# Two-layer decoder: the causal mask of the gated attention split between TensorE and GpSimd, and the closing of the expert layer in parts

## What was changed

The mask is written in two levels. Rows 96 to 127 of the tile of running sums now hold, for each group of four query rows, a one; the same rows of the selecting tile hold 1e30 for the keys behind that group. So one bf16 product gives running sum and coarse mask together. What lies above the diagonal inside a group of four is set to zero by GpSimd behind the exponential. The selecting tiles are filled by GpSimd, two pairs ahead, and the two half products of the chunk decay become one full one. The closing is spread over three steps, and the transposes, the softplus, the running sums and the splits of the weights move to other steps.

```diff
             def d_decays(g):
+                pe.wait_ge(sem("d_sl"), g + 1)
                 out = take(pe, 0, sem("d_el"), g + 1)
-                for hh in range(2):
-                    m = mm(out[hh * DH:(hh + 1) * DH, :], sel[:, 2 * p + hh:2 * p + hh + 1].to_broadcast([P, DH]),
-                           lsel_b[b % 2], start=True, stop=True)
-                m.then_inc(sem("d_lp"), 1)
+                mm(out[:, :], selE[g % 2][:, :], lsel_b[b % 2], start=True, stop=True).then_inc(sem("d_lp"), 1)

             def d_decay_to(g, hh):
                 out = take(pe, 1 - hh, sem("d_dm"), 2 * g + hh + 1)
-                mm(out[:, :], sel[:, 2 * p + hh:2 * p + hh + 1].to_broadcast([P, P]), lsel_b[b % 2],
-                   start=True, stop=False)
-                mm(out[:, :], ident_b[:, :], mask[:, :], start=False, stop=True).then_inc(sem("d_la"), 1)
+                mm(out[:, :], selM[2 * (g % 2) + hh][:, :], lsel_b[g // 8 % 2], start=True, stop=True).then_inc(sem("d_la"), 1)
...
             # VectorE, d_at: scores times decay
-                    dve.wait_ge(sem("d_dm"), 2 * g + hh + 1)
+                    dve.wait_ge(sem("d_mk"), 2 * g + hh + 1)
...
             # GpSimd, phase_d (selE, selM and rows 96 to 127 of lselD are set once ahead of it)
+                def pick(g):
+                    for hh in range(2):
+                        h = 2 * (g % 8) + hh
+                        i = G.tensor_copy(selM[2 * (g % 2) + hh][0:3 * 32, :], sel[0:3 * 32, h:h + 1].to_broadcast([3 * 32, P]))
+                    p = 2 * (g % 8)
+                    G.tensor_copy(selE[g % 2][0:3 * 32, :].rearrange("k (h d) -> k h d", h=2),
+                                  sel[0:3 * 32, p:p + 2].unsqueeze(2).to_broadcast([3 * 32, 2, DH])).then_inc(sem("d_sl"), 1)
+                pick(0)
+                pick(1)
                 for g in range(32):
+                    for hh in range(2):
+                        pool.wait_ge(sem("d_dm"), 2 * g + hh + 1)
+                        dm = v3(dmD[g % 2][:, hh * S:(hh + 1) * S], NT)
+                        G.affine_select(dm, dm, [[0, NT], [1, P]], ALU.is_ge, zero, base=0, channel_multiplier=-1)\
+                            .then_inc(sem("d_mk"), 1)
+                    if g + 2 < 32:
+                        pick(g + 2)
                     pool.wait_ge(sem("d_silu"), 2 * g + 1)
...
             # the order of the steps, on the engines that they concern
+        SPLITS_AT = {0: (3,), 1: (4,), 2: (5, 6), 3: (7,)}     # before: two a step from step 0
+        ALPHA_AT = (4, 2, 2)                                   # before: 2 (PE d_alpha, DVE d_z, ACT d_softplus)
+        SUMS_AT = (5, 4, 4)                                    # before: 4 (PE d_sums, DVE d_lsel, ACT d_kdec)
-                    if g in (1, 5, 9):
+                    if g in (3, 7, 11):
                         turn_x(PC + g // 4 + 1)
-                    if g in (0, 4, 8):
-                        close_x(MOE[2], g // 4 + 1)
+                    if g < 12:
+                        close_step(MOE[2], g // 4 + 1, g % 4)  # 0: sum, 1: statistics, 2: normalization
                     if g < 32:
                         d_at(g)
                         d_kd(g)
+                        if b + 1 < NB and s == ALPHA_AT[b] + 1:
+                            d_sp(b + 1)                        # before: right behind d_z, in the same step
```

More of the change, by code:

```diff
@@ L73 @@
           "tri": (520, 584), "tile": (584, 584 + TILES0), "slot": (584 + TILES0, 584 + 2 * TILES0),
-          "sel": (662, 678), "mask": (678, 1190)}
-NCONSTS = 1190
-NKEPT = 662
+          "sel": (662, 678)}
+NCONSTS = 678
+NKEPT = NCONSTS
 def decoder(nc, T):
@@ L109, in decoder @@
         cst = sb("cst", [P, NKEPT])
-        mask = sb("mask", [P, S], BF16)
-        ident_b = sb("ident_b", [P, P], BF16)
+        selM = [sb(f"selM{i}", [P, P], BF16) for i in range(4)]
+        selE = [sb(f"selE{i}", [P, P], BF16) for i in range(2)]
         sel = sb("sel", [P, H], BF16)
@@ L183, in decoder @@
         assert a <= WORK, a
-        masks_in = work[:, end_a + 8:end_a + 8 + NCONSTS - NKEPT]
         xgM, a = carve(0, XW, NX)
@@ L299, in decoder @@
         dve_chain, act_chain, pool_chain = sem("dve_chain"), sem("act_chain"), sem("pool_chain")
-        dma_in = {k: sem("dma_" + k) for k in ("x0", "x", "small", "masks", "late", "woA",
+        dma_in = {k: sem("dma_" + k) for k in ("x0", "x", "small", "late", "woA",
                                                "A", "B", "D", "E", "zero", "wC", "wF", "out")}
@@ L793, in d_decays @@
                     pe.wait_ge(sem("d_lsel"), b + 1)
+                pe.wait_ge(sem("d_sl"), g + 1)
                 out = take(pe, 0, sem("d_el"), g + 1)
-                for hh in range(2):
-                    m = mm(out[hh * DH:(hh + 1) * DH, :], sel[:, 2 * p + hh:2 * p + hh + 1].to_broadcast([P, DH]),
-                           lsel_b[b % 2], start=True, stop=True)
-                m.then_inc(sem("d_lp"), 1)
+                mm(out[:, :], selE[g % 2][:, :], lsel_b[b % 2], start=True, stop=True).then_inc(sem("d_lp"), 1)
             def d_decay_to(g, hh):
-                b, p = g // 8, g % 8
                 out = take(pe, 1 - hh, sem("d_dm"), 2 * g + hh + 1)
-                mm(out[:, :], sel[:, 2 * p + hh:2 * p + hh + 1].to_broadcast([P, P]), lsel_b[b % 2],
-                   start=True, stop=False)
-                mm(out[:, :], ident_b[:, :], mask[:, :], start=False, stop=True).then_inc(sem("d_la"), 1)
+                mm(out[:, :], selM[2 * (g % 2) + hh][:, :], lsel_b[g // 8 % 2], start=True, stop=True).then_inc(sem("d_la"), 1)
             def d_proj(g, i):
@@ L874, in phase_d @@
                 d_alpha(0)
-                for t in range(NT):
+                for t in (0, 1):
                     d_v(0, 0, t)
                 d_sums(0)
+                for t in (2, 3):
+                    d_v(0, 0, t)
                 d_proj(0, 0)
@@ L916, in phase_d @@
                         if b + 1 < NB:
-                            if s == 2:
+                            if s == ALPHA_AT[b]:
                                 d_alpha(b + 1)
-                            if s == 4:
+                            if s == SUMS_AT[b]:
                                 d_sums(b + 1)
@@ L1017, in _ @@
             act.dma_start(W0[:, 1024:2048], T["L0_attn_Wk"]).then_inc(dma_in["A"], 16)
-            act.dma_start(masks_in, T["consts"][:, NKEPT:NCONSTS]).then_inc(dma_in["masks"], 16)
             loaded(act, "small", DMA_COUNT["small"])
@@ L1404, in _ @@
             loaded(dve, "small", DMA_COUNT["small"])
-            loaded(dve, "masks")
+            loaded(dve, "small", DMA_COUNT["small"])
             V.tensor_scalar(x_ext[:, :, D + 1], const("slot")[:, 0:NB * NT], 2.0, None, ALU.mult)
-            V.tensor_copy(ident_b[:, :], ident)
-            V.tensor_copy(sel[:, :], const("sel", masks_in, NKEPT))
-            V.tensor_copy(mask[:, :], const("mask", masks_in, NKEPT)).then_inc(consts_ready, 1)
+            V.tensor_copy(sel[:, :], const("sel")).then_inc(consts_ready, 1)
             NU = NB * UNITS
@@ L1674, in close_x, with close_step, close_sum @@
             def close_x(m_, b):
+                close_sum(m_, b)
+                ln_stats(res)
+                ln_apply(res, x_all[:, 4 * b:4 * b + 4, :]).then_inc(x_ready, 1)
+            def close_step(m_, b, part):
+                if part == 0:
+                    close_sum(m_, b)
+                elif part == 1:
+                    ln_stats(res)
+                    ln_rstd()
+                elif part == 2:
+                    ln_apply(res, x_all[:, 4 * b:4 * b + 4, :], rstd=False).then_inc(x_ready, 1)
+            def close_sum(m_, b):
                 x = x_all[:, 4 * b:4 * b + 4, :]
@@ L1688, in close_x @@
                         link(i)
-                ln_stats(res)
-                ln_apply(res, x).then_inc(x_ready, 1)
             def d_split_x(b):
@@ L1851, in phase_d @@
                         d_kd(g)
-                    for i in range(3 + 2 * g, min(5 + 2 * g, len(D_SPLITS))):
+                        if b + 1 < NB and s == ALPHA_AT[b] + 1:
+                            d_sp(b + 1)
+                    for i in SPLITS_AT.get(g, ()):
                         d_split_w(i)
@@ L1871, in phase_d @@
                         if b + 1 < NB:
-                            if s == 2:
+                            if s == ALPHA_AT[b]:
                                 d_z(b + 1)
-                                d_sp(b + 1)
-                            if s == 4:
+                            if s == SUMS_AT[b]:
                                 d_lsel(b + 1)
@@ L1986, in phase_d @@
                 enter(pool, 3)
-                G.memset(lselD, 0.0).then_inc(sem("d_zero"), 1)
-                for g in range(32):
+                group = lselD.bitcast(BF16)[3 * 32:P, :]
+                link(G.memset(lselD[0:3 * 32, :], 0.0))
+                link(G.memset(group, 1.0))
+                zero = pool.to_reg(0.0)
```

(15 more changed lines are left out.)

## The program it belongs to

```python
q = silu(x @ Wq); k = silu(x @ Wk); v = x @ Wv           # per head
log_alpha = -softplus(x @ Wa + ba)                       # one number per row and head
cum = cumsum(log_alpha, axis=rows)
diff = cum[:, :, :, None] - cum[:, :, None, :]
decay = exp(where(causal, diff, -inf))
o = ((q @ k.T) * decay) @ v
o = groupnorm(o) * gn_w + gn_b
out = (o * sigmoid(x @ Wg)) @ Wo
```

## The kernel as it stood

| what | value |
|---|---|
| time, median of 3 runs | 1575.19 us (1573.14 to 1575.98) |
| the profiled execution: its time | 1560.23 us |
| its span in the trace | 1558.1 us |
| mean granted clock of TensorE | 0.923 |
| busy: PE, DVE, ACT, POOL | 82%, 53%, 54%, 32% |
| share of the chain that ended last: PE, DVE, issue, ACT | 65%, 17%, 7%, 6% |

### Its profile

How to read it: one execution, slowest core, us unless ns; L and a number is a source line. 1 busy time by engine, 2 the same in 40 slices (tenths; PEclk the granted TensorE clock), 3 DMA queues, 4 the chain that set the end, 5 groups by cost and what they waited for, 6 DMA issues and landing times.

```text
span 1558.1 us, 22556 instructions
## 1 busy us (share of the span) xinstructions
PE 1278.9 (82%) x6903; PEld 740.6 (48%) x6934; DVE 829.2 (53%) x2634; ACT 834.6 (54%) x1893; POOL 492.1 (32%) x463
## 2 busy tenths in 40 slices
PE   5999999999999997977655957788889887787552
PEld 2434434443343335544424954566666664444342
DVE  3543454354443436467742347676677766466535
ACT  4777677667767734545322535465465663344122
POOL 2555455545545521221433430010111010221332
PEclk9999999999999999998786988899999998898676
DMA  7235322220000000000025841000000000000053
GB/s 214 56 73 86 62 56 56 56 79 1 1 1 1 1 1 0 1 1 1 14 95 152 244 125 41 1 2 1 1 1 1 1 2 1 28 1 1 21 150 107
DMA packets 77700, 67.55 MB, mean 43 GB/s; under 512 B 5040, under 2 KB 68656, under 8 KB 77328
## 3 DMA queue, kind: packets, MB, share of 16 engines
q1 hardware_dynamic: 73488, 57.69, 15.1%
q0 software_dynamic: 3520, 7.27, 1.3%
q10 hardware_dynamic: 576, 1.16, 0.2%
HBM read 37.69 MB, written 28.41 MB: 42 GB/s over the span
## 4 chain that ended last, share of the span: by engine, by line
PE 65%; DVE 17%; issue 7%; ACT 6%; SPq 2%; DMA 1%; POOL 1%; ACTq 0%; POOLq 0%; DVEq 0%
PE bank L551 8%; PE bank L533 7%; PE bank L541 7%; PE bank L480 6%; PE bank L656 3%; PE bank L523 3%; PE bank L613 3%; PE bank L721 3%; PE bank L627 3%; PE bank L729 2%; PE bank L859 2%; PE bank L827 2%; PE bank L642 2%; DVE work L1391 2%; PE bank L816 1%
## 5 line engine op out<-in xcount | busy, mean ns | idle before, releaser
L1915 POOL TENSOR_TENSOR work<-work 128x512 f32<-128x512 f32 x256 | 266.1, 1040 | 271.5 <-DVE work L1399 271.5
L997 ACT ACTIVATE work<-bank,work 128x512 f32<-128x512 f32 x256 | 176.5, 689 | 116.9 <-DVE work L1391 116.9
L1391 DVE TENSOR_REDUCE work<-bank 128x1 f32<-128x512 f32 x256 | 176.5, 690 | 77.7 <-PE bank L533 77.4
L541 PEld LDWEIGHTS bank<-cst,work 128*128 128x128 f32 x1024 | 110.5, 140 | 163.8 <-issue 105.0
L541 PE MATMUL bank<-cst,work 128*128 128x128 f32 x1024 | 159.7, 283 | 6.3 <-ACT work L1005 6.0
L1399 DVE RECIPROCAL work<-work 128x1 f32<-128x1 f32 x256 | 41.9, 164 | 223.1 <-ACT work L997 222.7
L1005 ACT ACTIVATE work<-bank 128x512 f32<-128x512 f32 x256 | 152.6, 597 | 0.5 <-PE bank L541 0.5
L533 PE MATMUL bank<-work 64*128 64x512 f32 x512 | 144.5, 641 | 3.4 <-ACT work L997 3.4
L1993 POOL TENSOR_TENSOR work<-work 128x512 f32<-128x512 f32 x32 | 40.8, 1275 | 329.1 <-PE bank L859 288.2
L551 PE MATMUL bank<-work 128*64 128x512 f32 x512 | 137.4, 617 | 0.7 <-ACT work L1005 0.7
L1955 POOL TENSOR_TENSOR work<-work 128x1232 f32<-128x1232 f32 (+1 forms) x32 | 55.5, 1734 | 254.6 <-DVE work L1472 254.6
(11 more groups left out here) (241 smaller groups left out, 2429.8 us busy)
## 6 DMA issues: line engine op xcount, KB each, us to landing
xs<-gat SPq DMA_DIRECT2D x18, 1040.0 KB, 11.4
W<-in_w SPq DMA_DIRECT2D x30, 322.0 KB, 3.2
W<-in_w SPq DMA_DIRECT2D x23, 193.0 KB, 2.3
work<-xs SPq DMA_DIRECT2D x62, 65.0 KB, 3.0
gat<-yt SPq DMA_DIRECT2D x12, 256.0 KB, 3.1
work<-in_w SPq DMA_DIRECT2D x9, 322.0 KB
W<-in_v SPq DMA_DIRECT2D x1, 2048.0 KB, 11.3
x_ext<-in_x SPq DMA_DIRECT2D x4, 256.0 KB, 8.4
```

The costliest lines, as they stand in the source:

```text
L541: m = nc.tensor.transpose(out[:, k * P:(k + 1) * P], pA[u % 5][:, k * P:(k + 1) * P], ident)
L997: A(pA[u % 5], bank[u % 3][:, :], ACT.Exp, bias=nmax[:, u % 8:u % 8 + 1], accum_out=rsum[0][:, u % 8:u % 8 + 1]).then_inc(sem("a_e"), 1)
L1391: V.tensor_reduce(nmax[:, u % 8:u % 8 + 1], bank[u % 3][:, :], AX, ALU.max, negate=True)\
L1915: G.tensor_tensor(pA[u % 5], pA[u % 5], rsum[1][:, u % 8:u % 8 + 1].to_broadcast([P, S]), ALU.mult)\
```

## Forecast, written ahead of the run

The prediction took TensorE, with short passages over VectorE, to bound the gated attention. From 1575 us it took 18 for products, 10 for closings and 3 for softplus, and gave back 3 for GpSimd: 1547 us, range 1530 to 1564.

## On the chip

Run time stayed within half a per cent, down by 0.17%.

The kernel after took 1572.73 us (median of 17 runs, 1566.72 to 1574.63), the kernel before, in 17 runs beside it, 1574.34 us. The ratio is 0.9983, with a 95% interval of 0.9975 to 0.9992: 2.7 us faster (the two medians are 1.6 us apart), where 28 us were forecast, and outside the range of 1530 to 1564 us. The profiled execution of after took 1571.91 us, with a span of 1570.2 us and a mean granted clock of 0.915.

The account below looks back on a forecast made before the run.

Parts of the forecast that it names:

- 18 from the products that go: Gated attention: two mask products removed and two half products made one per pair, 0.56 us, over 32 pairs 18 us.
- 13 from the moved closings and softplus: TensorE stalls in gated attention: closings in parts save 10 of 19 us excess, later softplus 3 us.
- 3 given back to GpSimd: Gated attention: 3 us lost to traffic of GpSimd's selects and copies beside VectorE and to waits in some periods.
- a stretch with TensorE busy 36.4 of 40 us: Gated attention at full clock: the chain of waits stays on TensorE, so matmul time that goes there is time that ends.
- the forecast's term for one pair: Gated attention, per pair of heads: 0.22 + 0.22 us for two mask products, 0.12 for the joined product, 0.56 us.
- The slack between the exponentials and the products that read them: Gated attention: 7.8 us between a pair's exponentials and their product, enough for two selects of 2.5 us together.
- the way to slower in which GpSimd sets the period: Gated attention: selects and copies cost 2 us each, GpSimd needs 11.3 us a pair, about 1617 us; slower had chance 0.07.
- the constants at the start: Kernel start: constants no longer loaded were not waited for by TensorE, so they give nothing.
- the direction: Whole kernel: faster, with chance 0.87, against 0.06 for the same and 0.07 for slower.

## Looking back

### Why the prediction was wrong

It forecast 28 us less: 18 from the products that go, 13 from the moved closings and softplus, 3 given back to GpSimd. A step here is the time from the group statistics of one pair to those of the next, steps 3 to 33; the lead-in is what lies ahead of them, from GpSimd's clearing of the tile of running sums. Traces are compared with the second one of the kernel before, which spans 1569.3 us; its time of 1571.5 us lies among those of the other runs of that kernel. Measured were 2.7 us (ratio 0.9983, interval 0.9975 to 0.9992).

**The main cause: TensorE's time isn't the stage's time.** The forecast read a stretch with TensorE busy 36.4 of 40 us as bound by it, and said that matmul time that goes there is time that ends. That step failed. The busy time fell much as forecast, by 16.8 us over the stage, and the stage by 6.1. With the 14 us of products put back, each decay product written twice, the kernel was only 0.2% or 3 us slower than the kernel after. In a trace with the new masks alone, the 31 steps are 9.1 us shorter in place of 18: 14 of them are shorter by about 0.6 us, which was the forecast's term for one pair. Others end on VectorE or ScalarE: the removed products stood ahead of a place where TensorE waits for the silu, for an exponential or for a bank, and the wait took up what the products gave. In step 24 TensorE's busy time fell from 10.06 to 9.33 us, its wait for VectorE's silu grew from 0.37 to 1.02, and the step took 11.18 and 11.17.

**What idling costs.** In steps 17 and 25 TensorE, busy 4.07 us of the 6.3 ahead of the products that end the step, where it had been busy 4.72, was granted 0.64 of its clock over them, the mean of a fall to 1.2 GHz, where it had been 1.00 (2.4 GHz). They took 4.7 us in place of 3.1, and the steps 11.0 in place of 9.5. The Trainium skill says of this clock, on the page "TensorE: Matmul & The Clock Gate" (What's actually happening): "the default state is throttled, and activity releases the throttle"; these rows agree, with 0.64 behind 4.07 us of work and 1.00 behind 4.72. With the score products of those steps written twice they took 9.5 us again, but the step behind each then took 11.0 in place of 9.4, so that over both nothing was won. With four times the scores in step 10 the products that end it ran at 1.00 in place of 0.50 and it took 12.8 us in place of 15.9, while the step ahead of it took 10.6 in place of 9.0. What decides a single fall stays open: in the kernel with each decay product twice, one of two steps with the same instructions fell and the other didn't. Over the whole kernel the median granted clock of the runs was 0.915 after and 0.922 to 0.924 before; with the new masks alone it was 0.917, with the new order alone 0.925, with each decay product twice 0.924 and without GpSimd's selects 0.923. So the lower clock came with the new masks, and it went both when products were put back and when the selects were left out.

**The closings of the expert layer: 13 us forecast, with the softplus, for stalls that mostly moved.** Steps 5 and 9 fell from 18.6 and 15.3 us to 12.9 and 9.0; steps 6 and 10 rose from 8.3 and 10.1 to 15.3 and 15.9. The statistics of the closing fall into a step in which VectorE has four gated products or the next running sums, so a wait of up to 4.6 us stands there, in step 10 with a clock of 0.50 behind it. The new order alone, with the old masks, was 0.23% or 3.6 us faster (interval 0.12 to 0.33%); in the traces its lead-in is 2.5 us shorter, the steps 0.6. On top of the new masks it cost 2.0 us in the traces: 388.3 us against 386.3 from GpSimd's clearing to the last statistics.

**GpSimd: 3 us allowed, more found, in another way.** The slack between the exponentials and the products that read them held: no product waited for a select, and the way to slower in which GpSimd sets the period didn't come about (two selects of 0.64 us and copies of about 0.33). But with the selects left out, and the fillings of the selecting tiles behind the first two pairs, the kernel's ratio to before was 0.9946 in place of 0.9983, some 6 us. In the traces lead-in and steps together are 7.9 us shorter so, 4.9 of it in the lead-in, where the weights are split and which had grown by 3.3 us with the masks alone. There VectorE's instructions on SBUF tiles stretched beside GpSimd's: a subtraction of 0.69 us took 2.38, and VectorE was busy 40.7 us in place of 37.9 without the selects. In step 10 two small instructions of the closing took 0.61 and 0.60 us beside the selects, 0.16 without them. The Trainium skill has this, on the page "SBUF — State Buffer" (SBUF: two separate sides), of the ports that VectorE and GpSimd share: "The shared pair is an **exclusive lock**, not a bandwidth split"; the trace agrees, as GpSimd's copies and its product ended 1.84 us behind the subtraction's start, and the subtraction took 1.69 us longer than alone. Without the selects the granted clock of the lead-in was 0.82 in place of 0.71; what belongs to the clock and what to VectorE isn't separated.

**What held:** the size of the term per pair (0.56 us forecast, 0.64 in the plain steps), the constants at the start (the last exponential of the first attention starts at 545.2 us, and at 544.9 before), and the direction.

**Left open:** most of the 3.8 us that the traces show from the lead-in to the last statistics is given back behind them. The next attention took 129.4 us in place of 126.9, with the same 429 products and a clock of 0.86 in place of 0.90, in after and then in before:

```profile
1316.00:1445.40 129.40, 99.41 (x429) 58.82 (x427) 76.36 (x247) 52.68 (x90) 24.31 (x21) 0.86 0.03 9
```

```profile
1318.80:1445.70 126.90, 95.91 (x429) 57.15 (x427) 76.37 (x246) 52.54 (x90) 24.27 (x21) 0.90 0.03 9
```

It also took 129.4 us with the masks alone and without the selects, 127.1 with the order alone, and 126.7 with each decay product written twice, at a clock of 0.89. So it goes with the products that were removed from the stage ahead of it, not with the selects; by what way the clock is lower there is not shown.

### What to carry to other kernels

Before counting removed work as time, take the steps of the stage one by one and ask which engine ends each; a busy share of 90% hides the steps that end elsewhere. Look at the granted clock before and after as well: an engine with less to do ahead of a wait can come out of it slower. Work cut into parts must go to steps where its engine has room: here the parts fell into the steps in which VectorE was fullest. Work moved to an idle engine can cost without any wait in the profile; compare the durations of the same instructions on the engine beside it.

### What the runs showed of the hardware that was not expected

Repeating products that change nothing can make the step that they stand in shorter: with the score products of two steps written twice, just ahead of where TensorE would idle, each took 9.5 us in place of 11.0. The step behind took the 1.6 us back. (The kernel with these and four times the scores in step 10 had a ratio to before of 0.9925, but most of that lies outside the stage and isn't explained.) And two traces of one kernel, equal within 0.04 us in nearly every late step of one stage, differed by 11 us in the span; the whole difference lay outside that stage, so stages, not spans, should be compared.
